# Cross-attention's prologue between the steps of the recurrent layer's last tail, and PSUM banks of their own for six of that tail's products

**Profiler page.** How to read it: one execution, slowest core, us unless ns; L and a number is a source line. 1 busy time by engine, 2 the same in 40 slices (tenths; PEclk the granted TensorE clock), 3 DMA queues, 4 the chain that set the end, 5 groups by cost and what they waited for, 6 DMA issues and landing times. The chain is left out here.

```text
span 3556.9 us, 59841 instructions
## 1 busy us (share of the span) xinstructions
PE 3185.4 (90%) x18432; PEld 2273.4 (64%) x18432; DVE 2339.9 (66%) x4518; ACT 1236.0 (35%) x3438; POOL 1433.8 (40%) x1447
## 2 busy tenths in 40 slices
PE   6899999999999999999985688888888699999999
PEld 4565555555565555555542566666666499999998
DVE  4988989888888888898882455555555443333333
ACT  2232232223223232223222466666666422222221
POOL 2655556554556456555550344444444100000000
PEclk9899999999999999999987899999999799999999
DMA  4000110101000100100002211111110110000000
GB/s 143 11 22 25 31 31 8 31 26 31 15 24 25 32 28 10 29 28 25 16 9 107 84 43 48 36 42 42 48 36 25 63 36 35 35 35 35 35 26 28
DMA packets 95086, 127.73 MB, mean 36 GB/s; under 512 B 21568, under 2 KB 46912, under 8 KB 94880
## 3 DMA queue, kind: packets, MB, share of 16 engines
q1 hardware_dynamic: 94880, 125.21, 11.0%
HBM read 83.22 MB, written 25.17 MB: 30 GB/s over the span
## 5 line engine op out<-in xcount | busy, mean ns | idle before, releaser
L626 POOL TENSOR_TENSOR st<-st,r_ 128x512 f32<-128x512 f32 x512 | 694.6, 1363 | 797.1 <-DVE st L612 797.1
L612 DVE TENSOR_TENSOR_SCAN st<-w_,kv 128x512 f32<-128x512 f32 x512 | 764.3, 1495 | 0.0
L414 PE MATMUL bank<-x,W 128*128 128x256 f32 x2048 | 544.9, 412 | 0.0
L414 PEld LDWEIGHTS bank<-x,W 128*128 128x128 f32 x2048 | 395.5, 203 | 109.7 <-issue 37.1
L1328 POOL TENSOR_SCALAR sc<-sc,rden 128x256 f32<-128x256 f32 x512 | 254.2, 510 | 442.9 <-DVE rden L1301 442.8
L596 DVE TENSOR_TENSOR kv<-bank,k_ 128x510 f32<-128x510 f32 x512 | 343.7, 674 | 108.2 <-PE bank L538 95.1
L1668 DVE CAST glh<-gl 128x256 fp32r<-128x256 f32 x256 | 76.9, 300 | 414.8 <-ACT gl L1658 414.8
L538 PEld LDWEIGHTS bank<-vhl,toall 64*128 64x128 f32 x1024 | 150.6, 191 | 310.5 <-issue 149.0
L1282 DVE CUSTOM_DVE_ANT_0 sc<-bank,mneg 128x256 f32<-128x256 f32 x512 | 195.3, 418 | 203.3 <-PE bank L1239 188.9
L538 PE MATMUL bank<-vhl,toall 64*128 64x256 f32 x1024 | 255.0, 339 | 80.4 <-DVE kv L596 79.9
L1658 ACT ACTIVATE gl<-bank,fcb 128x256 f32<-128x256 f32 x256 | 121.6, 475 | 534.2 <-PE bank L1062 521.2
(11 more groups left out here) (178 smaller groups left out, 6347.9 us busy)
## 6 DMA issues: line engine op xcount, KB each, us to landing
W<-in_w_b SPq DMA_DIRECT2D x12, 1024.0 KB, 9.1
x_t<-in_x SPq DMA_DIRECT2D x16, 512.0 KB, 3.7
vhl<-vhi SPq DMA_DIRECT2D x256, 32.0 KB, 1.8
vhl<-vlo SPq DMA_DIRECT2D x256, 32.0 KB, 1.8
x<-in_x SPq DMA_DIRECT2D x16, 512.0 KB, 3.9
scratch<-xk SPq DMA_DIRECT2D x16, 512.0 KB, 2.9
h_in<-scratch SPq DMA_DIRECT2D x16, 512.0 KB, 3.6
cx<-in_ctxt SPq DMA_DIRECT2D x16, 512.0 KB, 3.8
```

What stands on the lines that cost most here:

```text
L414: last = pe.matmul(bank[:, half * T:(half + 1) * T], W[:, wt, i, c * 128:(c + 1) * 128], x5[:, g, i, :], start=(i == 0), stop=(i == EC - 1))
L612: dve.tensor_tensor_scan(st[:, n % NRING].rearrange("p c t -> p (c t)"), w_[:, par, two, :].rearrange("p c t -> p (c t)"), kv[:, n % NKV]. ...
L626: pool.tensor_tensor(st[:, n % NRING], st[:, n % NRING], r_[:, par, 2 * cp:2 * cp + 2, :], ALU.mult).then_inc(S_POOL.sem, 1)
```

**Timings so far.**

| what | before |
| --- | --- |
| measured time, median of 3 | 3565.33 us |
| profiled execution, its own time | 3558.65 us |
| its span | 3556.9 us |
| TensorE busy | 3185.4 us (90%) |
| VectorE busy | 2339.9 us (66%) |
| GpSimd busy | 1433.8 us (40%) |
| ScalarE busy | 1236.0 us (35%) |
| TensorE busy in 1880 to 1900 us | 12.40 of 20.00 us, granted clock 0.76 |
| TensorE busy in 1900 to 1920 us | 14.14 of 20.00 us, granted clock 0.75 |
| TensorE busy in 1940 to 1980 us | 14.98 of 40.00 us, granted clock 0.67 |
| TensorE busy in 1980 to 2100 us | 95.83 of 120.00 us, granted clock 0.94 |

**Computes.**

```python
def layer0(x, state, ...):            # recurrent layer, 16 batches, 256 tokens, 512 features
    xn = ln(x); sx = token_shift(xn, state[:, 1])
    w, r, k, v, g = ...               # mixed inputs times weights; w = exp(-exp(..)), g = silu(..)
    outs = scan(s -> k v + w s; out = r (u k v + s))
    att = group_norm(outs) * gn_w + gn_b
    x = x + att * g @ Wo.T
    xn2 = ln(x); sx2 = token_shift(xn2, state[:, 0])
    xk, xr = xn2 + sx2 * ffn_maa_k, xn2 + sx2 * ffn_maa_r
    rr = sigmoid(xr @ ffn_Wr.T); kk = square(relu(xk @ ffn_Wk.T))
    return x + rr * (kk @ ffn_Wv.T)

def layer1(hidden, context, mask, ...):  # cross-attention, 16 heads, then an MLP of 2048
    x = ln(hidden)
    q, k, v = x @ q_w + q_b, context @ k_w + k_b, context @ v_w + v_b
    out = softmax(where(mask, q k^T * scale, min)) @ v
    hidden = out @ cproj_w + cproj_b + hidden
    return hidden + gelu(ln(hidden) @ fc_w + fc_b) @ proj_w + proj_b
```

**Change tried.** The prologue of phase B moves into the last tail of phase A, step by step between the tail's own. What waits before it is now `end_s` (the scan and all before it are done) in place of `end_a`; `end_a` stays ahead of the rounds of attention. The inputs of batches 0 and 1 are asked for right after the scan, before the six weight loads of the MLP; the four weight loads of attention move to slot 12 of the last round. Tiles that the tail still uses are laid out so that the prologue's tiles do not lie over them. In the last tail alone wo1, fk1, fr0, fr1, fv0 and fv1 no longer go through KB but through four banks that the projections used, and their waits for KB's readers fall away; wo0, the transposes and fk0 stay in KB.

```diff
+        OWN = {"wo1": PB[0], "fk1": PB[1], "fr0": XB[0], "fr1": XB[1], "fv0": PB[0], "fv1": PB[1]}
+
+        def last_one(b):
+
+            return isinstance(b, int) and b == B - 1
+
+        def kbank(b, name):
+            return OWN.get(name, KB) if last_one(b) else KB
...
         def k_pe_wo(pe, b, j, u):
             if u == 0:
                 if j:
-                    pe.wait_ge(K_DVE.sem, K_DVE.count(b, "x10"))
+                    if not last_one(b):
+                        pe.wait_ge(K_DVE.sem, K_DVE.count(b, "x10"))
...
             for c in (2 * u, 2 * u + 1):
-                last = pe.matmul(KB[:, :], att[:, c, j * 128:(j + 1) * 128], W[:, WO, c, :],
+                last = pe.matmul(kbank(b, f"wo{j}")[:, :], att[:, c, j * 128:(j + 1) * 128], W[:, WO, c, :],
                                  start=(c == 0), stop=(c == EC - 1))
...
+                if slot == 12 and isinstance(i, int) and i == B - 1:
+                    do("first_b", 0)
...
             do("x1", B - 1)
-            do("first_b", B - 1)
...
             do("S_end", B - 1)
             do("N", B - 1)
+            first("end_s")
             do("N_out", B - 1)
+            first("b_stat", 0)
             do("N_affine", B - 1)
             do("N_gate", B - 1)
...
+            first("b_norm", 0)
+            first("b_split", 0)
+            both("wo", 0)
+            first("b_turn", 0, 0)
+            first("b_turn", 0, 1)
+            first("b_cx", 0)
+            first("b_hn", 0)
+            both("wo", 1)
+            do("k_stat", B - 1)
+            first("b_need", 0)
+            first("b_k", 0, 1, 0)
+            first("b_k", 0, 1, 1)
+            do("k_norm", B - 1)
+            do("k_turn", B - 1, 0)
+            do("k_turn", B - 1, 1)
+            first("b_qk", 0, 1, 0)
+            do("k_shift", B - 1)
+            first("b_k", 0, 0, 0)
+            first("b_k", 0, 0, 1)
+            do("k_xk", B - 1)
+            do("k_xr", B - 1)
+            first("b_qk", 0, 0, 0)
+            first("b_split", 1)
+            both("fk", 0)
+            first("b_k", 0, 1, 2)
+            first("b_k", 0, 1, 3)
+            both("fk", 1)
+            first("b_stat", 1)
+            both("fr", 0)
+            first("b_norm", 1)
+            both("fr", 1)
+            both("fv", 0)
+            both("fv", 1)
+            first("b_need", 1)
+            do("save", B - 1)
...
+        def sp_first(sp):
+            end_s(sp)
+            sp.wait_ge(saved, 16 * (B - 1))
+            sp_h(sp, 0)
+            sp_cx(sp, 0)
+            sp_mk(sp, 0)
+            for dst, src in loads_b:
+                sp.dma_start(dst, src).then_inc(b_in1, 16)
             sp_h(sp, 1)
             sp_cx(sp, 1)
```

More of the change, by code:

```diff
@@ L92, in build @@
         half_gn = sb(ca, "half_gn", [128, 2, EC])
+        same = sb(ca, "same", [128, 128])
+        g2 = sb(ca, "g2", [128, EC, T])
+        att = sb(ca, "att", [128, EC, T])
+        sq = sb(ca, "sq", [128, EC, T])
+        x1 = sb(ca, "x1", [128, TJ, E])
+        stat2 = sb(ca, "stat2", [128, TJ, 6])
+        mv2 = sb(ca, "mv2", [128, TJ, 2])
+        pr2 = sb(ca, "pr2", [128, EC])
+        xl = sb(ca, "xl", [128, TJ, E])
+        xn2 = sb(ca, "xn2", [128, EC, T + 1])
+        xk = sb(ca, "xk", [128, EC, T])
+        xr = sb(ca, "xr", [128, EC, T])
         m1 = sb(ca, "m1", [128, EC, NG * MAA])
@@ L97, in build @@
         d1 = sb(ca, "d1", [128, EC, DEC])
-        same = sb(ca, "same", [128, 128])
         toall = sb(ca, "toall", [128, EC, 128], F32R)
@@ L122, in build @@
         vhl = sb(ca, "vhl", [128, 2, EC, T], F32R)
-        g2 = sb(ca, "g2", [128, EC, T])
         s0t = sb(ca, "s0t", [128, 2, EC, S])
@@ L129, in build @@
         st = sb(ca, "st", [128, NRING, 2, T])
-        att = sb(ca, "att", [128, EC, T])
-        sq = sb(ca, "sq", [128, EC, T])
         th = sq[:, 0:2, :]
@@ L134, in build @@
         vmean = zv[:, 0, 0:128].rearrange("p (c h) -> p c h", c=EC)
-        x1 = sb(ca, "x1", [128, TJ, E])
-        stat2 = sb(ca, "stat2", [128, TJ, 6])
-        mv2 = sb(ca, "mv2", [128, TJ, 2])
         ve2 = small[:, 8:10]
@@ L140, in build @@
         nmr, nmr2 = small[:, 12:14], small[:, 14:16]
-        pr2 = sb(ca, "pr2", [128, EC])
-        xl = sb(ca, "xl", [128, TJ, E])
-        xn2 = sb(ca, "xn2", [128, EC, T + 1])
         sx2 = xl[:, :, :].rearrange("p j (a t) -> p (j a) t", a=2)
-        xk = sb(ca, "xk", [128, EC, T])
-        xr = sb(ca, "xr", [128, EC, T])
         kk = sx2
@@ L722, in k_pe_fk @@
                 if h:
-                    pe.wait_ge(K_ACT.sem, K_ACT.count(b, "relua"))
+                    if not last_one(b):
+                        pe.wait_ge(K_ACT.sem, K_ACT.count(b, "relua"))
                 else:
@@ L728, in k_pe_fk @@
             for i in cs:
-                last = pe.matmul(KB[:, u * T:(u + 1) * T], W[:, FWK, i, c * 128:(c + 1) * 128],
+                last = pe.matmul(kbank(b, f"fk{h}")[:, u * T:(u + 1) * T], W[:, FWK, i, c * 128:(c + 1) * 128],
                                  xk[:, i, :], start=(i == 0), stop=(i == EC - 1))
@@ L737, in k_pe_fr @@
                     pe.wait_ge(K_DVE.sem, K_DVE.count(b, "xr"))
-                pe.wait_ge(K_ACT.sem, K_ACT.count(b, "relub" if j == 0 else "th0"))
+                if not last_one(b):
+                    pe.wait_ge(K_ACT.sem, K_ACT.count(b, "relub" if j == 0 else "th0"))
             for c in (2 * u, 2 * u + 1):
-                last = pe.matmul(KB[:, :], xr[:, c, j * 128:(j + 1) * 128], Wf[:, 0, c, :],
+                last = pe.matmul(kbank(b, f"fr{j}")[:, :], xr[:, c, j * 128:(j + 1) * 128], Wf[:, 0, c, :],
                                  start=(c == 0), stop=(c == EC - 1))
@@ L746, in k_pe_fv @@
             if u == 0:
-                if j:
+                if last_one(b):
+                    if j == 0:
+                        pe.wait_ge(K_ACT.sem, K_ACT.count(b, "kkb"))
+                elif j:
                     pe.wait_ge(K_DVE.sem, K_DVE.count(b, "rv0"))
@@ L751, in k_pe_fv @@
             for c in (2 * u, 2 * u + 1):
-                last = pe.matmul(KB[:, :], kk[:, c, j * 128:(j + 1) * 128], Wf[:, 1, c, :],
+                last = pe.matmul(kbank(b, f"fv{j}")[:, :], kk[:, c, j * 128:(j + 1) * 128], Wf[:, 1, c, :],
                                  start=(c == 0), stop=(c == EC - 1))
@@ L780, in k_act_fk @@
             act.wait_ge(K_PE.sem, K_PE.count(b, f"fk{halves[h]}"))
-            act.activation(kh, KB[:, :].rearrange("p (c t) -> p c t", c=2), ACT.Relu).then_inc(K_ACT.sem, 1)
+            act.activation(kh, kbank(b, f"fk{h}")[:, :].rearrange("p (c t) -> p c t", c=2), ACT.Relu).then_inc(K_ACT.sem, 1)
             act.wait_ge(K_ACT.sem, K_ACT.count(b, f"relu{halves[h]}"))
@@ L788, in k_act_fr @@
             act.wait_ge(K_PE.sem, K_PE.count(b, f"fr{j}"))
-            act.activation(tr[:, j, :], KB[:, :], ACT.Tanh, scale=0.5).then_inc(K_ACT.sem, 1)
+            act.activation(tr[:, j, :], kbank(b, f"fr{j}")[:, :], ACT.Tanh, scale=0.5).then_inc(K_ACT.sem, 1)
         def k_dve_wo(dve, b, j, u):
@@ L796, in k_dve_wo @@
             dve.wait_ge(K_PE.sem, K_PE.count(b, f"wo{j}"))
-            dve.tensor_tensor(x1[:, j, :], x1[:, j, :], KB[:, :], ALU.add).then_inc(K_DVE.sem, 1)
+            dve.tensor_tensor(x1[:, j, :], x1[:, j, :], kbank(b, f"wo{j}")[:, :], ALU.add).then_inc(K_DVE.sem, 1)
         def k_dve_stat(dve, b):
@@ L839, in k_dve_fv @@
             dve.wait_ge(K_PE.sem, K_PE.count(b, f"fv{j}"))
-            dve.scalar_tensor_tensor(tr[:, j, :], tr[:, j, :], 1.0, KB[:, :], ALU.add, ALU.mult)\
+            dve.scalar_tensor_tensor(tr[:, j, :], tr[:, j, :], 1.0, kbank(b, f"fv{j}")[:, :], ALU.add, ALU.mult)\
                .then_inc(K_DVE.sem, 1)
@@ L952, in phase_a, with first, both @@
             do("x1", B - 1)
-            do("first_b", B - 1)
+            def first(name, *more):
+                if name in p:
+                    p[name](eng, *more)
+            def both(name, j):
+                do(name, B - 1, j, 0)
+                do(name, B - 1, j, 1)
             do("S_end", B - 1)
             do("N", B - 1)
+            first("end_s")
             do("N_out", B - 1)
+            first("b_stat", 0)
             do("N_affine", B - 1)
             do("N_gate", B - 1)
[L959 to L965, removed]
+            first("b_norm", 0)
@@ L967, in build, with end_s @@
+            do("save", B - 1)
         a_done = [X_PE, X_ACT, X_DVE, X_POOL, P_PE, P_ACT, P_DVE, G_PE, G_ACT, G_DVE, S0_DVE, S_PE, SO_PE, S_DVE, S_POOL,
                   S_ACT, SA_ACT, N_PE, N_ACT, N_DVE, K_PE, K_ACT, K_DVE, K_POOL]
+        s_done = [n for n in a_done if n not in (N_PE, N_ACT, N_DVE, K_PE, K_ACT, K_DVE, K_POOL)]
+        def end_s(eng):
+            for s in s_done:
+                eng.wait_ge(s.sem, B * s.per)
         def end_a(eng):
@@ L978, in build @@
         cb = ctx.enter_context(ExitStack())
[L979 to L987, removed]
-        mneg = sb(cb, "mneg", [128, T])
[L989 to L996, removed]
```

(54 more changed lines are left out.)

**Forecast.** The prediction took the seam, not an engine, to bound the kernel here: 44.7 us fall away, 1.5 remain and 4.5 are added, so 39 us less, 3526 us, range 3517 to 3538.

**Effect.** Faster: a run takes 1.1% less time than it did.

The changed kernel took 3530.58 us (median of 4 runs, 3519.46 to 3540.66) against 3569.06 us before (median of 4): a ratio of 0.989, 95% interval 0.9856 to 0.9924, so it is faster, by 1.1%. Timed again (6 runs against 17) it took 3519.61 us against 3572.28 us, a ratio of 0.9844 (0.9809 to 0.988).

A forecast was written before the change was run, and what follows sets the result against it.

The forecast's parts named there:

- The main cause: Seam before attention: prologue moved ahead of the last tail's store, so 44.7 us from store to first maximum fall away.
- The tail, 4.5 us longer: Last tail of phase A: moved prologue work, less eviction waits taken back, makes it 4.5 us longer.
- 6 us of products: TensorE's path in the last tail: the third pair of key or query chunks and two transposes add about 6 us.
- GpSimd's split: Last tail: splitting the normalised input, second half 4.30 us, stands ahead of the tail's statistics, delaying them about 3 us.
- The pair of key chunks that had no idle time to go into: Last tail, TensorE: third pair, not fitting the idle gaps; a pair was read as 4.6 us at the lower clock.
- The banks: Last tail: products' own banks take back some five eviction waits of about 0.8 us.
- The second input: Sync queue: 24.08 us issuing six weight loads delays batch two's input, VectorE stands 16.27 us; asking earlier removes this.
- Behind the store: After the last tail's store: only the mask, first scores and first maximum remain, about 1.5 us.
- The strongest counter-case: Tail's in-order queues wait for prologue transfers and splits; 55 us growth would give 3577 us; chance of slower 0.02.

**Why the prediction was right, and where its terms were not.**

**The main cause.** It was forecast that the gain comes from taking the whole prologue off the path behind the store. That is what happened: the time from the store of the last tail to attention's first maximum fell from 47.6 to 5.3 us. Call the time from the scan's last product to that first maximum the seam: it was 113.4 us before, 65.2 with the whole change, and 69.5 with the prologue moved and the products left in their shared bank. So 43.9 of the 48.1 us are the move. Two runs divide the 48.1: with only the second batch's input asked for ahead of the weight loads the seam fell by 17.1 us, and with the whole change but that batch left late by 25.5 us; the batch's statistics and normalisation, 4.5 us, stand behind the store in both.

**The time.** 3526 us were forecast, with 3517 to 3538 as the range, and 3530.58 was measured: inside. The closeness is partly luck. The forecast gain was 39 us; the seam really fell by 48.1 us, and two timings gave 38.5 and 52.7 us, since the scan's end moves between 1869 and 1891 us from run to run. All times together (10 of the changed kernel, 36 of the kernel before) have medians 47.8 us apart, so the forecast gain was some 9 us too small. With the layout and the early weight loads alone the ratio was 1.0007 (0.9982 to 1.0031), so that movement is no cost of the change.

**The tail, 4.5 us longer: this step failed.** The prediction added 6 us of products and 3 us of GpSimd's split to the tail and took some 4 us off for five waits that the banks make needless (which makes 5; it put 4.5). The tail became 5.8 us shorter, from 65.7 to 59.9 us. With the prologue moved but without the banks it took 64.2 us, against 65.7 before, and that difference has the size by which wo0 differs from run to run (the output product's first half, 5.2 against 6.8 us), so on balance the added work cost nothing that can be told from scatter. Three things were mis-sized. The products between the steps kept TensorE busy before fk0 (the first half of the feed-forward's key product), so that fk0 took 3.6 us at a granted clock of 1.00 in place of 6.5 at 0.56; the prediction has no term for this. The pair of key chunks that had no idle time to go into took 3.0 us, from 1928.20 to the next product at 1931.19, and not 4.6 us. That 4.6 was misread as the price at the lower clock: of the stretch from 1954.42 to 1959.05 only the part up to 1957.76 had a granted clock of 0.50, and the rest 0.98. And GpSimd's split, expected to delay the tail's statistics by 3 us, was done at 1915.05, when VectorE's mean, started at 1914.89 for 0.25 us, was just done as well: no delay. By sections, the time from the scan's last product to the tail's transposes grew by 0.2 us, from there to fk1 (the key product's second half) it fell by 1.8 us, and from fk1 to the store by 4.2 us.

**The banks.** The prediction gave them some five waits of about 0.8 us, 4 us in all. On top of the moved prologue they gave 4.3 us, and alone about 8.0 us, of which up to 1.6 us is the run-to-run length of wo0. Right in mechanism; alone, two vanished waits of 0.69 us each took 1.87 us with them, 0.25 us apiece more than the idle time.

**The second input.** The prediction read the 24.08 us of the sync queue as time to issue six loads. That reading was wrong: 20.7 us of it was the wait of the third load for VectorE's weight split, whose source it overwrites; after the change, where nothing is waited for, the six take 8.16 us. The conclusion, that the input must be asked for ahead of those loads, held all the same. With only that order changed the seam fell by 17.1 us and the kernel took 3555.33 us against 3570.23 us; with the change made but this input left behind the weights, the seam was 22.7 us longer than with the whole change, 4.5 us of it the batch's statistics and normalisation.

**Behind the store.** 1.5 us were forecast from the store's landing to the first maximum; it is 2.3 us (1953.15 to 1955.48), the 16 score products taking 2.09 us at a granted clock of 0.50. The strongest counter-case, a tail whose in-order queues wait for the prologue's transfers until it is some 55 us longer, did not come: the only wait for such a transfer in the tail is 0.28 us, VectorE's for the first input.

**What to carry to other kernels.**

A prologue of short dependent steps can go between the steps of the last tail ahead of it almost for nothing where that tail leaves engines idle: here 80 matrix instructions were added to the tail, and even without the banks it did not grow (64.2 us against 65.7). A small load that someone waits for belongs ahead of bulk loads on its queue; here its place behind them cost 17 to 18 us. A merged row of DMA issues must be taken apart before it is read as issue time: it may hide a wait, here 20.7 of 24.08 us. Where a part of the program scatters by half the effect or more, measure the effect between two moments of the trace.

**What was not expected of the hardware.**

TensorE's granted clock varied over the same work: rounds of the scan with the same 513 products took 112.7 us at 0.97 or 115.7 us at 0.94 within one run, and wo0, behind some 7 us without a matmul in each kernel, took 5.2 us in two and 6.5 to 6.8 us in five of the seven profiles that show it by itself. The scan's end lay anywhere from 1869 to 1891 us, a spread of almost half of this change's effect; what decides a round's length was not tried.
